# Normalisations of an audio tower moved into the expert layers and run as pipelines over batches

## What was changed

The first normalisation (`n0`) and the third (`n2`) are no stages of their own any more; their steps stand in `stage_moe` ahead of the router, written as a software pipeline over the eight batches in which each engine does one step for each of up to four neighbouring batches in an iteration. The normalised rows go straight into the tile `xn` that the scatter reads, and `xT` stays in SBUF; in the last expert layer the residual rows stay in SBUF too, in the first they are still stored. Gamma and beta of the Mamba layer's LayerNorm, and the remainder of the weights, move from VectorE to GpSimd; the weights' splitting is interleaved with the pipeline, one expert an iteration. The second normalisation (`n1`) stays a stage; it becomes a pipeline over batches with four buffers for loads and stores. PSUM is one tensor, of which the normalisation and the expert tiles name parts.

```diff
-                    if later(i):
-                        sp.wait_ge(stored, 16 * N_ST * S * i)
-                    sp.dma_start(h[:, s], tiles(h_in[S * i + s])).then_inc(h_loaded[s], 16)
-                    if added is not None:
-                        sp.dma_start(y[:, s], added[S * i + s]).then_inc(y_loaded[s], 16)
+            for b in range(B):
+                if b >= S:
+                    sp.wait_ge(stored[b % S], 32 * (b // S))
+                    sp.wait_ge(xn_ready, b - S + 1)
+                sp.dma_start(h[:, b % S], tiles(h_in[b])).then_inc(loaded[b % S], 16)
+                sp.dma_start(y[:, b % S], tiles(added[b])).then_inc(loaded[b % S], 16)
...
+            for b in range(B):
+                act.wait_ge(h_ready, b + 1)
+                act.dma_start(tiles(res_s[b]), h[:, b % S]).then_inc(stored[b % S], 16)
+                act.wait_ge(turned, b + 1)
+                if b >= S:
+                    act.wait_ge(stored[b % S], 32 * (b // S))
+                nc.scalar.activation(split(xT[:, b % S]), halves(pb[b % 2]), ACT.Copy).then_inc(xT_ready, 1)
+                act.wait_ge(xT_ready, b + 1)
+                act.dma_start(xT_s[b], xT[:, b % S]).then_inc(stored[b % S], 16)
...
+            step = chain(dve, dve_step, 0)
+            def apply(b):
+                dve.wait_ge(rstd_ready, b + 1)
+                if b >= 2:
+                    dve.wait_ge(turned, b - 1)
+                ln_apply(nc, xn[:, b % 2], h[:, b % S], mv[:, b % 2], rstd[:, b % 2]).then_inc(xn_ready, 1)
+            for b in range(B):
+                dve.wait_ge(loaded[b % S], 32 * (b // S) + 32)
+                nc.vector.tensor_tensor(h[:, b % S], h[:, b % S], y[:, b % S], ALU.add).then_inc(h_ready, 1)
+                dve.wait_ge(h_ready, b + 1)
+                ln_stats(nc, h[:, b % S], stats[:, b % 2], mv[:, b % 2], var_eps[:, b % 2], step, spare[:]).then_inc(var_ready, 1)
+                if b:
+                    apply(b - 1)
+            apply(B - 1)
...
+            for b in range(B):
+                pool.wait_ge(var_ready, b + 1)
+                nc.gpsimd.tensor_tensor(rstd[:, b % 2], var_eps[:, b % 2], mhalf[:], ALU.pow).then_inc(rstd_ready, 1)
+def stage_moe(nc, a, stage, top, h_in, xs_s, ys_s, wsc, pool_sems, mixed=None, res_s=None, affine=None, out=None):
...
+    O = int(mixed is not None)
+    HS = 4 if O else B
...
+                sp.dma_start(gamma[:], rows(a["attn_ln_g"], T)).then_inc(s_loaded, 16)
+                sp.dma_start(beta[:], rows(a["attn_ln_b"], T)).then_inc(s_loaded, 16)
             for b in range(B):
-                load_xT(b)
-            for b in range(B):
-                sp.dma_start(xn[:, b, :, 0:D], tiles(xn_s[b])).then_inc(xn_loaded, 16)
+                if O:
+                    if b >= 2:
+                        sp.wait_ge(sums_ready, b - 1)
+                    for d in range(2):
+                        sp.dma_start(fb[:, b % 2, d], mixed[2 * b + d]).then_inc(fb_loaded[b % 2], 16)
+                if b >= HS:
+                    sp.wait_ge(h_stored[b % HS], 16 * (b // HS))
+                    sp.wait_ge(xn_ready, b - HS + 1)
+                sp.dma_start(res[:, b % HS], tiles(h_in[b])).then_inc(h_loaded[b % HS], 16)
...
+            def read_sums(b):
+                act.wait_ge(turn_done, b + 1)
+                if b >= 2:
+                    act.wait_ge(g_scaled, b - 1)
+                nc.scalar.activation(turned[:, b % 2].rearrange("p (a k) c -> p a (k c)", a=2), tiles3(pa[b % 2]),
+                                     ACT.Copy, scale=0.5).then_inc(turned_ready, 1)
+            def silu(b):
+                act.wait_ge(g_ready, b + 1)
+                nc.scalar.activation(gl[:, b % 3], gl[:, b % 3], ACT.Silu).then_inc(silu_ready, 1)
+            def read_back(b):
+                act.wait_ge(xn_turned, b + 1)
+                if b >= 2:
+                    act.wait_ge(lg_done, b - 1)
+                if affine is None:
+                    ins = nc.scalar.activation(split(xT[:, b % 2]), halves(pb), ACT.Copy)
+                else:
+                    ins = nc.scalar.activation(split(xT[:, b % 2]), halves(pb), ACT.Identity,
+                                               scale=vec[:, 0:1], bias=vec[:, 1:2])
+                ins.then_inc(xT_ready, 1)
...
+            for it in range(B + O + 1):
+                if O and it < B:
+                    read_sums(it)
+                if 1 <= it <= E:
+                    store_w(it - 1)
+                if it < E:
+                    split_hi(it)
+                if 0 <= it - O - 1 < B:
+                    if res_s is not None:
+                        act.wait_ge(res_ready, it - O)
+                        act.dma_start(tiles(res_s[it - O - 1]), res[:, (it - O - 1) % HS]).then_inc(h_stored[(it - O - 1) % HS], 16)
+                    read_back(it - O - 1)
+                if O and it < B + 1 and it >= 1:
+                    silu(it - 1)
+            if top == 2:
+                act.wait_ge(gap_ready, 1)
+                nc.scalar.activation(gate[:, 1], gate[:, 0], ACT.Exp).then_inc(exp_ready, 1)
...
+            def root(var_ready, rstd_ready, b, r):
+                pool.wait_ge(var_ready, b + 1)
+                nc.gpsimd.tensor_tensor(rstd[:, b % 2, r], var_eps[:, b % 2, r], mhalf[:], ALU.pow).then_inc(rstd_ready, 1)
+            def gamma_beta(b):
+                pool.wait_ge(g_scaled, b + 1)
+                at = gl[:, b % 3]
+                nc.gpsimd.tensor_tensor(at, at, gamma[:].unsqueeze(1).to_broadcast([T, NT, D]), ALU.mult).then_inc(gb_step, 1)
+                pool.wait_ge(gb_step, b + 1)
+                nc.gpsimd.tensor_tensor(at, at, beta[:].unsqueeze(1).to_broadcast([T, NT, D]), ALU.add).then_inc(g_ready, 1)
+            pool.wait_ge(dve_consts, 4)
+            pool.wait_ge(s_loaded, 16 * N_S)
+            for it in range(B + O + 1):
+                if 0 <= it - O < B:
+                    root(var1_ready, rstd1_ready, it - O, 0)
+                if 0 <= it - O - 1 < B:
+                    root(var2_ready, rstd2_ready, it - O - 1, 1)
+                if O and 0 <= it - 1 < B:
+                    gamma_beta(it - 1)
+                if it < E:
+                    pool.wait_ge(whi_ready, it + 1)
+                    nc.gpsimd.tensor_tensor(ws[:, it % 2, :, 1], wf[:, it % 2], ws[:, it % 2, :, 0], ALU.subtract).then_inc(wlo_ready, 1)
...
+            def add_directions(b):
+                dve.wait_ge(fb_loaded[b % 2], 32 * (b // 2) + 32)
+                if b >= 2:
+                    dve.wait_ge(turn_done, b - 1)
+                nc.vector.tensor_tensor(sums[:, b % 2], fb[:, b % 2, 0], backward(fb[:, b % 2, 1]), ALU.add).then_inc(sums_ready, 1)
+            def first_stats(b):
+                if O:
+                    dve.wait_ge(turned_ready, b + 1)
+                else:
+                    dve.wait_ge(h_loaded[b % HS], 16 * (b // HS) + 16)
+                x = turned[:, b % 2] if O else res[:, b % HS]
+                ln_stats(nc, x, stats[:, b % 2, 0], mv[:, b % 2, 0], var_eps[:, b % 2, 0], step, spare[:]).then_inc(var1_ready, 1)
+            def first_apply(b):
+                dve.wait_ge(rstd1_ready, b + 1)
+                x = turned[:, b % 2] if O else res[:, b % HS]
+                ln_apply(nc, gl[:, b % 3], x, mv[:, b % 2, 0], rstd[:, b % 2, 0]).then_inc(g_scaled, 1)
+                if not O:
+                    dve.wait_ge(g_scaled, b + 1)
+                    nc.vector.tensor_tensor(res[:, b], res[:, b], gl[:, b % 3], ALU.add).then_inc(res_ready, 1)
+            def second_stats(b):
+                if O:
+                    dve.wait_ge(silu_ready, b + 1)
+                    dve.wait_ge(h_loaded[b % HS], 16 * (b // HS) + 16)
+                    nc.vector.tensor_tensor(res[:, b % HS], res[:, b % HS], gl[:, b % 3], ALU.add).then_inc(res_ready, 1)
+                    dve.wait_ge(res_ready, b + 1)
+                x = res[:, b % HS] if O else gl[:, b % 3]
+                ln_stats(nc, x, stats[:, b % 2, 1], mv[:, b % 2, 1], var_eps[:, b % 2, 1], step, spare[:]).then_inc(var2_ready, 1)
+            def second_apply(b):
+                dve.wait_ge(rstd2_ready, b + 1)
+                x = res[:, b % HS] if O else gl[:, b % 3]
+                ln_apply(nc, xn[:, b, :, 0:D], x, mv[:, b % 2, 1], rstd[:, b % 2, 1]).then_inc(xn_ready, 1)
...
+            for it in range(B + O + 2):
+                if O and it < B:
+                    add_directions(it)
+                if 0 <= it - O < B:
+                    first_stats(it - O)
+                if 0 <= it - O - 1 < B:
+                    second_stats(it - O - 1)
+                if 0 <= it - O < B:
+                    first_apply(it - O)
+                if 0 <= it - O - 1 < B:
+                    second_apply(it - O - 1)
+                if 0 <= it - O - 2 < B:
+                    choose(it - O - 2)
...
-            for e in range(E):
-                dve.wait_ge(whi_ready, e + 1)
```

(124 more changed lines are left out.)

60 lines of the change are left out of this document (21 added, 39 removed).

## The program it belongs to

```python
def _layernorm(x, axis=-1, eps=1e-05):
    m, v = jnp.mean(x, axis, keepdims=True), jnp.var(x, axis, keepdims=True)
    return (x - m) / jnp.sqrt(v + eps)

def _block(x, fw, bw, ln_g, ln_b):                       # L0 attention: two Mamba passes
    out = (_mamba(x, *fw) + jnp.flip(_mamba(jnp.flip(x, 1), *bw), 1)) * 0.5
    mu, var = out.mean(-1, keepdims=True), ((out - out.mean(-1, keepdims=True)) ** 2).mean(-1, keepdims=True)
    return jax.nn.silu((out - mu) * jax.lax.rsqrt(var + 1e-05) * ln_g + ln_b) + x
...
h = _L0_tok_ref(x, ...)                                  # (8, 750, 128)
h = h + _L0_attn_ref(_layernorm(h), ...)                 # _block
h = h + _L0_ffn_ref(_layernorm(h), ...)                  # 8 experts, best 1 for each row
h = h + _L1_attn_ref(_layernorm(h), ...)                 # softmax attention, 8 heads
h = h + _L1_ffn_ref(_layernorm(h), ln_g, ln_b, ...)      # its own LayerNorm, 8 experts, best 2 by softmax gates
```

## Baseline

| | |
|---|---|
| median of three runs | 4576.62 us |
| the profiled execution's own time / its span | 4582.78 / 4581.1 us |
| TensorE busy (share of the span) | 3052.9 us (67%) |
| VectorE busy | 2997.2 us (65%) |
| GpSimd busy | 2859.6 us (62%) |
| ScalarE busy | 2162.9 us (47%) |
| HBM read / written | 285.07 / 98.22 MB, 84 GB/s over the span |

### Profiler output for the unedited kernel

The page is one execution under the profiler, slowest core; times in us unless marked ns, Lnnn a source line. Parts: engine busy times, 40 slices in busy tenths (PEclk is TensorE's granted clock), DMA queues, the critical chain, the costliest instruction groups (busy, mean ns, idle before and its releaser), DMA issues. The chain is left out here.

```text
span 4581.1 us, 57198 instructions
## 1 busy us (share of the span) xinstructions
PE 3052.9 (67%) x13196; PEld 2099.5 (46%) x13196; DVE 2997.2 (65%) x6463; ACT 2162.9 (47%) x4259; POOL 2859.6 (62%) x3277
## 2 busy tenths in 40 slices
PE   3288888888889884123704899999899993021780
PEld 1134444444444442122601787778778783011770
DVE  4468888988888896422621778777878884221662
ACT  1155555555555552002501777777777782001550
POOL 2168898988888894106504877877877852146440
PEclk6588999989998996556955999999999996555995
DMA  9234443444434442254631000000000001262763
GB/s 149 76 96 111 100 107 94 112 99 105 103 93 110 105 105 65 74 180 141 203 81 50 1 11 5 9 11 5 11 9 9 4 8 35 90 200 63 231 226 88
DMA packets 318708, 386.56 MB, mean 84 GB/s; under 512 B 29091, under 2 KB 285124, under 8 KB 308436
## 3 DMA queue, kind: packets, MB, share of 16 engines
q1 hardware_dynamic: 239308, 293.55, 25.1%
q10 hardware_dynamic: 61640, 68.25, 4.6%
q0 software_dynamic: 17472, 21.66, 1.6%
HBM read 285.07 MB, written 98.22 MB: 84 GB/s over the span
## 5 line engine op out<-in xcount | busy, mean ns | idle before, releaser
L808 POOL TENSOR_TENSOR mb_dbu<-mb_du,mb_bb 128x375 f32<-128x375 f32 x1024 | 943.4, 942 | 134.6 <-DVE mb_du L847 70.4
L759 ACT ACTIVATE mb_da<-mb_dt,mb_a_neg 128x375 f32<-128x375 f32 x1024 | 559.3, 569 | 340.3 <-DVE mb_hs L894 293.7
L2053 POOL TENSOR_TENSOR at_pr<-at_pr,at_gs 125x750 f32<-125x750 f32 x384 | 551.8, 1437 | 30.3
L649 PE MATMUL mb_py<-mb_hcd,mb_ident 128*128 128x375 f32 x1152 | 527.4, 545 | 31.7 <-DVE mb_hcd L886 31.6
L894 DVE TENSOR_TENSOR_SCAN mb_hs<-mb_da,mb_hs,mb_dbu 128x375 f32<-128x375 f32 x512 | 488.0, 984 | 11.1 <-ACT mb_da L759 6.2
L894 DVE TENSOR_TENSOR_SCAN mb_hs<-mb_da,mb_dbu 128x375 f32<-128x375 f32 x512 | 455.4, 924 | 57.9 <-ACT mb_da L759 26.9
L794 POOL TENSOR_TENSOR mb_hcp<-mb_hs,mb_cc 128x375 f32<-128x375 f32 x448 | 424.0, 946 | 76.9 <-DVE mb_hs L894 69.9
L1972 DVE TENSOR_REDUCE at_mx<-at_sc 125x1 f32<-125x750 f32 x384 | 357.8, 932 | 156.7 <-PE at_sc L1758 156.1
L1964 DVE TENSOR_TENSOR at_plo<-at_pt,at_phi 125x375 fp32r<-125x375 f32 x768 | 384.3, 541 | 71.5 <-ACT at_phi L1859 65.4
L886 DVE TENSOR_TENSOR mb_hcd<-mb_hs,mb_cb 128x375 f32<-128x375 f32 x576 | 302.0, 526 | 115.8 <-PE mb_cb L632 115.6
L1770 PE MATMUL at_pt<-at_ident,at_pr 125*125 125x125 f32 x2304 | 357.0, 290 | 29.1 <-DVE at_plo L1964 15.4
(11 more groups left out here) (230 smaller groups left out, 6520.6 us busy)
## 6 DMA issues: line engine op xcount, KB each, us to landing
mb_bb<-brow SPq DMA_DIRECT2D x128, 750.0 KB, 5.6
f_wb<-wsc SPq DMA_DIRECT2D x62, 1028.0 KB, 5.5
mb_cc<-brow SPq DMA_DIRECT2D x224, 187.5 KB, 3.3
wsc<-f_ws ACTq DMA_DIRECT2D x16, 1024.0 KB, 7.2
f_xg<-xs SPq DMA_DIRECT2D x62, 193.5 KB, 5.5
n_h<-h SPq DMA_DIRECT2D x24, 375.0 KB
h<-n_h ACTq DMA_DIRECT2D x24, 375.0 KB
xT<-n_xT ACTq DMA_DIRECT2D x24, 375.0 KB
```

The costliest lines, as they stand in the source:

```text
L649: nc.tensor.matmul(py[:, c, 0:H], ident[:], (hcp if by_pool(n) else hcd)[:, x % 4], start=False, stop=(at_j % (UNITS // 2) >= UNITS // 2 - ...
L759: nc.scalar.activation(da[:, j % DA, 0:H], dt[:, d, c, k * H:(k + 1) * H], ACT.Exp, scale=a_neg[:, d, c, n:n + 1]).then_inc(da_ready, 1)
L808: nc.gpsimd.tensor_tensor(dbu[:, j % 4], du[:, d, c, k * H:(k + 1) * H], bb[:, g % 4, n % BN], ALU.mult).then_inc(dbu_ready, 1)
L2053: nc.gpsimd.tensor_tensor(pr[:, u % 3], pr[:, u % 3], gs[:, c:c + 1].to_broadcast([T, L]), ALU.mult).then_inc(scaled, 1)
```

## Expected

Where the change acts, latency and no engine was taken to bound the kernel; gains of 139 and 116 us ahead of the two scatters and 53 in the second normalisation sum to 308, giving 4268 us, within 4222 to 4318.

## Measured

New time over old: 0.9387, so faster.

The changed kernel takes 4296.73 us (median of four runs, 4289.4 to 4304.03), the kernel before 4576.96 us in the same comparison: a ratio of 0.9387, 95% interval 0.9369 to 0.9406. The profiled execution of the changed kernel takes 4299.53 us, and its span opens the page; the two rows are from its first part, busy us, share and instructions of each engine.

A forecast was written before the change was run, and what follows sets the result against it.

The forecast's parts named there:

- No engine bounds the kernel there; latency does: Mamba layer's end to first scatter: 284 us pass with VectorE, the busiest engine, working 113.10; rounds of loads, stores and barrier wait.
- The last expert layer, 127 us: Third normalisation and last expert layer up to its scatter: 83 to 127 us instead of 243, giving back 116 us.
- a quarter on 88 + 8 + 20 us: First stretch: VectorE's 88 us, 8 for the first load, about 20 to fill and drain, a quarter for lockstep waits.
- the 116 us that it was to give back: Gain forecast for the third normalisation and last expert layer up to its scatter, from 243 us to 127.
- The first expert layer, 145 us: Mamba layer's end to the first scatter: 88 to 145 us instead of 284, giving back 139 us.
- VectorE loses 15 and 10 us, so it keeps some 88: First stretch: gamma and beta (15 us) and the weights' remainder (10 us) leave VectorE, which keeps some 88 us of work.
- the 10 us for the weights' remainder: First stretch: VectorE loses 8 operations of 1.23 us, 10 us, when the weights' remainder leaves it.
- The second normalisation, 88 us: Second normalisation as a pipeline: loads 65 us plus 23 to start, drain and close, 88 instead of 141, gain 53 us.
- the pace of 4.04 us a load: Second normalisation: its sixteen loads of rows are issued 4.04 us apart and set the pipeline's pace, 65 us.
- The strongest way to be slower: Expert layers: in-order engines chain batches at some 38 and 32 us, stretches 304 and 256, kernel 4610 us; slower 0.02.
- Scatter, expert tiles and attention stay as they are: Rest of the kernel: scatter, expert tiles and attention were forecast to be unchanged.

## Looking back

### Why the prediction was right, and where it was off

The forecast was 4268 us within 4222 to 4318, and 4296.73 was measured. The direction, the place and the mechanism held: the time went from the stretches ahead of the two scatters and from the second normalisation, and 28 us of the forecast gain of 308 did not come. In the profiled executions the three rebuilt stretches gave 40 us less than forecast (15, 7 and 18), and 15 us that were not forecast came from the other stretches, 5 of them ahead of the change.

- **The main cause** of the gain is that the eight batches now overlap. With the fused layers kept but every engine finishing a batch before the next, the kernel took 4441.87 us: 145 us of the 280 are gone again. The other large part is the fusion: with the pipelines kept as stages of their own that store their rows in HBM and load them again, the kernel took 4400.23 us, 104 us more than the changed one, 79 of them in these two stretches. The stages ahead of the two scatters lost 233 us in all; about 150 of these are overlap and about 80 the missing second start, from whichever side the change is undone.
- **"No engine bounds the kernel there; latency does"**: right. In batch order VectorE idles 1.4 to 5.2 us at each hand-over and a batch of the first layer takes 28.28 us; in the pipeline it takes 15.69.
- **The last expert layer, 127 us**: 125.4 were measured, but by luck. VectorE was to keep 83 us there and was busy 100.4; the rest took 25 us instead of 44. The sum does not give 127 either: a quarter on 88 + 8 + 20 us is the 145 of the first layer, and the same on 83 + 8 + 20 is 139. And the 116 us that it was to give back were counted from 3820, while the stage's first DMA stood at 3828.72: the stretch before was 234.5 us and not 243, and 109.1 came.
- **The first expert layer, 145 us**: measured 159.8. The step that failed is "VectorE loses 15 and 10 us, so it keeps some 88": its busy time rose to 127.5 us. GpSimd holds VectorE up while it runs the operations that were moved to it: six operations that take 1.62 us took 6.79 beside them. With the three operations put back on VectorE its busy time fell to 113.6 us, the stretch to 144.8, the last layer's to 118.2, and the kernel took 4280.57 us. That this stretch equals the forecast's 145 us is chance, for VectorE does there the very work that the forecast had taken from it. A quarter more time for waits was added in the forecast, but not for this. A smaller slip is the 10 us for the weights' remainder: before, only 6.3 us of it stood in the first stretch and 4.3 in the last, the rest behind the start of the scatter.
- **The second normalisation, 88 us**: measured 105.8. The step that failed is the pace of 4.04 us a load, which was taken over from the kernel before, where no stores ran at the same time; beside stores one load was issued about every 6 us. Both figures belong to transfers over 125 partitions, which went at 95 to 114 GB/s with the DMA engines at a share of 0.35 to 0.38 and mostly 5 or 6 packets under way at a time, whether one queue carried them or two. With each of them given out as 112 and 13 partitions the stage took 58.0 us and the kernel 4258.04.
- **The strongest way to be slower**, batches chained at some 38 and 32 us: not what the pipeline did, and its price was too high; chained on purpose, a batch of the first layer took 28.28 us, and in that order the kernel still took 142 us less than the kernel before beside it (4583.87 us).
- **"Scatter, expert tiles and attention stay as they are"**: within 2 to 9 us. The last stretch is 8.6 us shorter. The loads of the residual rows beside the expert tiles are gone; that this is the reason is not shown. In the kernel with the old expert layers behind pipelined normalisations the stretch took 522.4 us and in those with the new ones 498.5 to 509. But the old layers also still split weights behind the scatter's start (the last remainder before stood at 4084.8, the first scatter at 4063.24), and no run tells the two apart.

The Trainium skill (SBUF — State Buffer, section Who interferes with whom) says that VectorE and GpSimd share a pair of ports, that a VectorE instruction with two inputs in SBUF or in a two-port mode contends for it with a GpSimd instruction that reads SBUF, and that the later one waits for the whole of the other instruction. The trace agrees: an add with two inputs in SBUF took 2.98 instead of 0.96 us beside a GpSimd operation of 2.33, and of the six single operations that write `xn` the longest took 2.38 us instead of 0.34. That these six run in a two-port mode no run here shows.

The Trainium skill (DMA: Bandwidth & Descriptors, section Why a DMA increments its semaphore by 16 and not by 1) says that a transfer from these queues uses the largest number of engines, up to 16, that divides the slowest dimension of both its sides; for 125 partitions that is 5, for 112 and 128 it is 16. The trace agrees: while only transfers over 125 partitions run, never fewer than 5 and mostly 5 or 6 packets are under way, at a share of 0.35 to 0.38, and with 128, or 112 and 13, the share is 0.9 and more. Five of 16 would be 0.31; the excess goes with the packets under way, 5.7 on average where the share is 0.36. Which engines carried them the trace does not tell.

### What to carry to other kernels

Where a stage has every engine idle for more than half of its time, try overlapping its batches first: here that was worth about twice as much as making two stages one and keeping the rows off HBM. Before work is moved to GpSimd to relieve VectorE, look at what VectorE runs at that moment; a busy time that grew after operations were taken away was here the sign that GpSimd held VectorE up. And where a DMA share stands still at a third while transfers queue up, try another number of partitions to each transfer: here that helped, and a second queue hardly did.

### What the runs showed of the hardware that was not expected

Work moved to GpSimd cost VectorE more than the work itself: three operations of 0.96, 0.96 and 1.22 us on VectorE became 5.2 us of waiting there. VectorE's six operations were held up by three GpSimd operations in a row (6.0 us of them within the 6.79).

Transfers over 125 partitions with 512-byte pieces ran at 95 and 103 GB/s on one queue (in the kernel before, and in the one with the normalisations as stages of their own) and at 105 to 114 GB/s on two together; with 3072-byte pieces the rate of the second normalisation's stage rose from 116 to 135 GB/s while the share of the engines did not rise (0.38 and 0.35); as 112 and 13 partitions 512-byte pieces ran at 220 to 270 GB/s for most of the time shown.
